# Attention phases with one-pass transposes, masks in F32R, PV of two key tiles together and a later projection of v

## The chip, the cores and the metric

The kernel runs on all 8 cores of one Trainium2 chip, each with one batch element of the input (512 rows of 128 channels); the cores do not exchange data. The metric is the device time in microseconds of the slowest core. PE is the matrix engine, PEld its weight loads, DVE, ACT and POOL the vector, scalar and general-purpose engines, SP the engine that issues most transfers.

## The reference

Eight phases follow each other on x: an attention, a feed-forward network, and so on, each with a residual and a layer norm (a0, m0, a1, f1, a2, m2, a3, m3). The three attentions that the change touches have 16 heads of 8 channels:

```python
x = _layernorm(x + _L0_attn_ref(x, ...))   # a0: layer norm first, rotary q and k, no mask
x = _layernorm(x + _L1_attn_ref(x, ...))   # a1: causal, ALiBi bias, temperature, no rotation
x = _layernorm(x + _L3_attn_ref(x, ...))   # a3: causal, rotary q and k, qkv without bias

att = jnp.einsum('bhqd,bhkd->bhqk', q, k) * scale
att = jnp.where(causal[None, None], att, -jnp.inf)
att = jax.nn.softmax(att, axis=-1)
out = jnp.einsum('bhqk,bhkd->bhqd', att, v)
```

a2 is an attention with one head of 128 channels and its own function; it uses the same mask tensors.

## The kernel before

`attention_phase` writes out one phase for all engines; `heads("a0"/"a1"/"a3", ...)` calls it. S = 512 positions are NT = 4 tiles of P = 128; the H = 16 heads are NG = 4 groups of HG = 4, each head with a slot of R = 32 rows. `q_cat` and `k_cat` hold, for each head, high and low parts of q and k (so that products in F32R, the reduced 4-byte format, add up to full precision), bias columns, and in column SHIFT of q the row maximum.

**Start of a phase.** PE transposes x, projects q and k for all tiles into banks 0 to 3, then v into bank 4 (v is written to `v_heads` by ACT, L435). DVE rotates or scales q and k of group 0, ACT, POOL and DVE write high parts, copies and low parts into `q_cat` and `k_cat`. `transpose_group(0)` then turns the keys, the queries and a second time the keys (L245, `transposes`, with the FP32 identity): ACT writes the masked keys of heads 0, 2 and 3 (L425) and the queries (L430), DVE those of head 1 from the second copy (L595). The other groups are transposed later (slots 7, 8 and 10 in a0, 6, 7 and 9 in the causal phases) and reach `k_maskT` through ACT and transfers issued by SP.

**Slots.** The rest is one loop over slots, each with one maxima fill (`max_fill`: scores of a query tile against the keys, L282, followed in the causal phases by a mask product in BF16, L306; DVE takes the row maximum, L614) and, LAG slots later, one exponential fill (`exp_fill`: scores the other way round with the shifted queries, L282; in the first two pairs of a1 with a mask product, L328; ACT takes the exponential into `probs`, L472). A pair of heads has NU = 8 fills in a0 and 6 in the causal phases. Two slots after a pair's last maximum (copied into `q_cat` by DVE, L622) PE transposes the queries again (L245, `into_turn`) and ACT copies them out (L466). `times_v(g, kt)` multiplies the probabilities of one key tile kt with v for the four heads of a group, each head in its own 32 columns of the array (L340, recorded as 8 products); `pv_at` gives its slot. In a3 and in the last pairs of a1 POOL first clears the part above the diagonal (L516). When a group is done, ACT copies the sums out (L458), PE transposes them (L245, operand `a_outT`) and DVE divides (L602, L604).

Every engine runs its list in order. PE waits before a maxima fill for the maximum of three fills ago (3 banks), before an exponential fill for the exponential that used its bank, at a pair's first exponential fill for ACT's copy of the shifted queries, and before PV for the exponentials and clearings that it reads. ACT waits for PV before it writes a slot of the ring `probs` again (RING = 16). `keep_clock_up` are products with zeros (L73).

## Time and profile before

| | us |
|---|---|
| median of 3 runs | 514.74 |
| lowest, highest | 514.3, 528.28 |
| the profiled execution | 510.58 |
| its span, slowest core (core 0) | 509.0 |
| the other cores' spans | 496.9 to 508.1 |

| engine, core 0 | busy us | share of the span |
|---|---|---|
| PE | 449.2 | 88% |
| PEld | 283.0 | 56% |
| DVE | 311.2 | 61% |
| ACT | 272.7 | 54% |
| POOL | 167.2 | 33% |

By the first and last instructions of each phase on core 0, a0 ends at about 91 us, a1 runs from 174 to 249 and a3 from 348 to 428. The starts in a timeline tell how closely work follows; the durations of products overlap, so their sum is more than the time that PE needs. A row "x4" is four instructions of one kind in one stretch, from the first start to the last end.

### The profile page before, as it was taken

The numbers are of one execution on the slowest core, as the hardware profiler recorded it, in microseconds if no ns is written. First come the engines' busy times: TensorE is split into PE (matmuls) and PEld (weight loads), VectorE is DVE, ScalarE is ACT, GpSimd is POOL, SyncE is SP. The second block draws the span as 40 slices with busy tenths as digits, with TensorE's granted clock in tenths as the row PEclk, the third lists the DMA queues.
The fourth block names the chain that finished last, engine by engine and source line by source line (L and its number), as shares of the span: only waits on it lengthen the run. The fifth ranks groups of instructions, "written<-read, shape, count | busy, mean of one in ns | idle before, by whom it ended". The sixth has DMA issues, their size and how long they took to land. (4 is left out here: it accounts for less than half of the span.)

```text
span 509.0 us, 8727 instructions; the slowest of 8 cores (496.9 to 509.0 us)
## 1 busy us (share of the span) xinstructions
PE 449.2 (88%) x2264; PEld 283.0 (56%) x2278; DVE 311.2 (61%) x633; ACT 272.7 (54%) x505; POOL 167.2 (33%) x205
## 2 busy tenths in 40 slices
PE   6899998887999799998899899688899989789993
PEld 3554544544767477554477455445666545556661
DVE  5797752749999556561542255664666515696984
ACT  2577664666766156555473332441665552846761
POOL 4500000537996020233142003421332230443770
PEclk9999999979999989999999988688888888769997
DMA  7349400000000075400000020003573000000000
GB/s 225 118 111 307 171 1 1 1 1 3 0 1 1 21 232 132 155 2 2 1 1 1 1 79 0 2 0 129 161 243 112 0 2 1 2 0 2 0 2 21
DMA packets 17206, 28.53 MB, mean 56 GB/s; under 512 B 2660, under 2 KB 14448, under 8 KB 16520
## 3 DMA queue, kind: packets, MB, share of 16 engines
q1 hardware_dynamic: 16724, 27.26, 17.2%
q10 hardware_dynamic: 436, 0.73, 0.6%
q8 instruction: 21, 0.34, 0.3%
q14 instruction: 25, 0.20, 0.1%
HBM read 15.92 MB, written 0.26 MB: 32 GB/s over the span
## 5 line engine op out<-in xcount | busy, mean ns | idle before, releaser
L614 DVE TENSOR_REDUCE a_maxima<-a_banks 128x1 f32<-128x512 f32 (+1 forms) x160 | 96.1, 634 | 45.0 <-PE a_banks L306 33.9
L472 ACT ACTIVATE a_probs<-a_banks 128x512 f32<-128x512 f32 (+2 forms) x160 | 82.5, 565 | 41.1 <-PE a_banks L282 38.0
L282 PE MATMUL a_banks<-a_k_maskT,a_qT 128*128 128x512 f32 (+1 forms) x192 | 72.5, 404 | 2.8 <-ACT a_qT L430 1.2
L282 PE MATMUL a_banks<-a_q_shiftT,a_k_maskT 128*128 128x512 f32 (+1 forms) x192 | 68.3, 399 | 5.4 <-ACT a_q_shiftT L466 4.9
L282 PEld LDWEIGHTS a_banks<-a_k_maskT,a_qT 128*128 128x128 f32 x192 | 38.3, 201 | 30.0 <-issue 28.8
L516 POOL TENSOR_SCALAR_AFFINE_SELECT a_probs<-a_probs 128x128 f32<-128x128 f32 (+1 forms) x84 | 27.7, 332 | 77.6 <-ACT a_probs L472 76.5
L1537 POOL TENSOR_TENSOR m_hid_lo<-m_gelu,m_hid_hi 128x512 fp32r<-128x512 f32 x23 | 33.1, 1453 | 35.3 <-DVE m_hid_hi L1589 21.9
L282 PEld LDWEIGHTS a_banks<-a_q_shiftT,a_k_maskT 128*128 128x128 f32 x192 | 36.1, 203 | 11.7 <-issue 10.1
L340 PE MATMUL a_banks<-a_probs,v_heads 128*32 128x512 f32 (+3 forms) x384 | 41.0, 518 | 1.2 <-POOL a_probs L516 1.2
L1011 POOL TENSOR_TENSOR m_up<-m_gate,m_up 128x512 f32<-128x512 f32 x21 | 29.2, 1392 | 9.2 <-ACT m_gate L991 9.1
L306 PE MATMUL a_banks<-mask_qk_sb,ident_b_sb 128*128 128x128 bf16 x128 | 30.0, 239 | 0.0
L1510 ACT ACTIVATE m_gelu<-m_hid_bank,m_b_sb 128x512 f32<-128x512 f32 x32 | 21.7, 684 | 13.8 <-PE m_hid_bank L702 10.6
L700 PE MATMUL m_out_bank<-m_hid_hi,m_w_hi 128*128 128x512 f32 x51 | 22.2, 434 | 6.9 <-POOL m_hid_lo L1537 3.3
L1003 POOL TENSOR_TENSOR m_w_lo<-weights,m_w_hi 128x384 fp32r<-128x384 f32 x20 | 24.2, 1217 | 10.8 <-ACT m_w_hi L941 10.8
L519 POOL TENSOR_TENSOR a_rstd<-a_var_eps,neg_half 128x4 f32<-128x4 f32 x3 | 3.1, 1024 | 71.4 <-DVE a_var_eps L63 71.4
L73 PE MATMUL a_banks<-zeros 128*128 128x512 bf16 x95 | 25.7, 408 | 0.7 <-PEq L2074 0.5
L245 PE MATMUL a_banks<-ident_sb,q_cat 128*128 128x128 f32 x144 | 23.4, 290 | 1.1 <-ACT a_qT L430 1.1
L1044 DVE TENSOR_TENSOR m_hid_lo<-m_up,m_hid_hi 128x512 fp32r<-128x512 f32 x22 | 23.6, 1082 | 0.9 <-ACT m_hid_hi L964 0.9
L602 DVE RECIPROCAL a_r_sum<-a_banks 128x16 f32<-128x16 f32 x12 | 3.0, 253 | 29.7 <-PE a_banks L245 29.7
L964 ACT ACTIVATE m_hid_hi<-m_up 128x512 fp32r<-128x512 f32 x22 | 13.9, 630 | 13.3 <-PE m_out_bank L702 11.7
L702 PE MATMUL m_out_bank<-m_hid_hi,m_w_lo 128*128 128x512 f32 x51 | 20.9, 410 | 0.0
L701 PE MATMUL m_out_bank<-m_hid_lo,m_w_hi 128*128 128x512 f32 x51 | 20.9, 409 | 0.0
(363 smaller groups left out, 967.4 us busy)
## 6 DMA issues: line engine op xcount, KB each, us to landing
a_k_maskT<-zeros SPq DMA_DIRECT2D x9, 1024.0 KB, 7.8
weights<-in_m_w SPq DMA_DIRECT2D x1, 4224.0 KB, 15.9
weights<-in_m_w SPq DMA_DIRECT2D x2, 2048.0 KB, 13.2
a_k_maskT<-a_kT SPq DMA_DIRECT2D x36, 64.0 KB, 2.0
weights<-in_f_h SPq DMA_DIRECT2D x2, 1024.0 KB, 9.8
weights<-in_m_w SPq DMA_DIRECT2D x1, 960.0 KB, 5.3
a_tables<-in_rope ACTq DMA_DIRECT2D x1, 512.0 KB
a_tables<-in_rope SPq DMA_DIRECT2D x1, 512.0 KB, 4.4
```

The lines of the kernel that those rows point to most:

```text
L73: nc.tensor.matmul(bank, const["zeros"][:, 0:P], const["zeros"][:, :], start=True, stop=True)
L245: m = nc.tensor.transpose(by_tile(bank)[:, t, :], tiles[t], ident[:, :])
L282: return nc.tensor.matmul(out, lhs, rhs, start=True, stop=not mask_follows)
L306: m = nc.tensor.matmul(bank[:, at + t * P:at + k_len[t]], ident_b[:, :], mask_qk[:, :], start=False, stop=True)
L340: m = nc.tensor.matmul(banks[R * j:R * j + R, ACC, S - lens[kt]:S], v_heads[:, kt, g * HG + j, :], probs[:, n % RING, i * lens[kt]:(i + 1) ...
L472: nc.scalar.activation(probs[:, n % RING, 0:len(some) * lens[kt]], banks[:, st_bank[n], 0:len(some) * lens[kt]], ACT.Exp, scale=exp_scale) ...
L516: nc.gpsimd.affine_select(first, first, pattern=[[0, len(some)], [1, P]], compare_op=ALU.is_ge, fill=0.0, base=0, channel_multiplier=-1).t ...
L614: V.tensor_reduce(maxima[pair % 2][:, t, first:first + len(some)], banks[:, S1[n % 3], 0:len(some) * k_len[t]].rearrange("p (j k) -> p j k ...
L1003: nc.gpsimd.tensor_tensor(w_parts[1][:, k % WRING, :], raw[:, k, :], w_parts[0][:, k % WRING, :], ALU.subtract).then_inc(w_lo_pool, 1)
L1011: nc.gpsimd.tensor_tensor(up[k % RING][:, :], gate[k % RING][:, :], up[k % RING][:, :], ALU.mult).then_inc(gated_done, 1)
L1044: V.tensor_tensor(hid[k % HRING][1][:, :], up[k % RING][:, :], hid[k % HRING][0][:, :], ALU.subtract).then_inc(hid_lo, 1)
L1537: nc.gpsimd.tensor_tensor(lo[:, :], gelu[i][:, :], hi[:, :], ALU.subtract).then_inc(lo_by_pool, 1)
```

## The change

- `transposes` takes the F32R form, with an identity converted to F32R (`ident_r`, written by DVE ahead of a0), where the source is `q_cat` or `k_cat`; x, the sums and the heads stay FP32.
- The mask and its identity are F32R instead of BF16.
- `times_v(g, c)` takes two key tiles, (0, 1) or (2, 3), after the last exponential of both; the ring has 18 slots instead of 16.
- v is projected one tile at a time behind the maxima fills of slots 1 to 4. ACT writes `v_heads` after the last copies of q and k.
- The second transpose of group 0's keys is gone: ACT masks heads 0 and 1 one after the other, and DVE copies the queries of group 0.
- `x_in` of a0 shares a buffer with `x_plus_bias`. The fills carry a list of blocks instead of one tile and its heads (`masked_on_dve` is false for every fill, so the fills hold what they held).

```diff
-        def last_exp(g, kt):
-            return max(n for n, (pair, at, _) in enumerate(EXP) if (pair // 2, at) == (g, kt))
+        CHUNKS = ((0, 1), (2, 3))
+
+        def last_exp(g, c):
+            return max(n for n, (pair, blocks) in enumerate(EXP)
+                       if pair // 2 == g and any(kt in CHUNKS[c] for kt, _, _ in blocks))
+        VALUES_AT = tuple(range(1, 1 + NT))
-        RING = 16
+        RING = 18
...
-        pv_at = {(g, kt): last_exp(g, kt) + (6 if last_exp(g, kt) + 3 >= TAIL else 4 if causal else 3)
-                 for g in range(NG) for kt in range(NT)}
+        pv_at = {(g, c): last_exp(g, c) + (6 if last_exp(g, c) + 3 >= TAIL else 4 if causal else 3)
+                 for g in range(NG) for c in range(len(CHUNKS))}
...
+                one_pass = tiles[0].dtype == F32R
                 for t in range(NT):
-                    m = nc.tensor.transpose(by_tile(bank)[:, t, :], tiles[t], ident[:, :])
+                    to = by_tile(bank)[:, t, :]
+                    m = (nc.tensor.transpose(to.bitcast(F32R), tiles[t], const["ident_r"][:, :]) if one_pass else
+                         nc.tensor.transpose(to, tiles[t], ident[:, :]))
...
-                if g == 0:
-                    transposes(K_COPY_BANK, stacked(k_cat, g), k_copy_psum)
...
-                if kt == 0:
+                if c == 0:
                     pe.wait_ge(*((outT_ready, g) if g else (kT_ready, NG - 1)))
-                for n, (pair, at, some) in enumerate(EXP):
-                    for i, j in enumerate(some if (pair // 2, at) == (g, kt) else ()):
-                        m = nc.tensor.matmul(banks[R * j:R * j + R, ACC, S - lens[kt]:S], v_heads[:, kt, g * HG + j, :],
...
+                for kt in CHUNKS[c]:
+                    for n, (pair, blocks) in enumerate(EXP):
+                        for tile, j, at in blocks if pair // 2 == g else ():
+                            if tile == kt:
+                                m = nc.tensor.matmul(banks[R * j:R * j + R, ACC, S - lens[kt]:S],
...
+                if slot in VALUES_AT:
+                    project_values(slot - VALUES_AT[0])
...
-            mask_keys(0).then_inc(masked_by_act, 1)
-            queries_out(0)
+            for j in (0, 1):
+                mask_keys(j).then_inc(masked_by_act, 1)
...
-            dve.wait_ge(k_copy_psum, 1)
-            V.tensor_scalar(k_maskT[0][:, 1, :], banks[:, K_COPY_BANK, :], head_mask[:, 1:2], None,
-                            ALU.mult).then_inc(masked_by_dve, 1)
+            dve.wait_ge(qT_psum, 1)
+            V.tensor_copy(qT[0][:, :], banks[:, Q_BANK[0], :]).then_inc(first_qT_ready, 1)
...
-        const = {n: sb(n + "_sb", [P, P], BF16) for n in ("ident_b", "mask_qk")}
+        const = {n: sb(n + "_sb", [P, P], F32R) for n in ("ident_b", "mask_qk")}
+        const["ident_r"] = sb("ident_r", [P, P], F32R)
...
+                nc.vector.tensor_copy(const["ident_r"][:, :], const["ident"][:, :])
```

The instructions of PE at the start of a1, before: the projections of q and k (128x256), of v (128x128, each with its bias product), zeros, then group 0's transposes and the first scores.

```order
L355 MATMUL a_banks<-a_w_qkv,a_xT 128x256 x4
L358 MATMUL a_banks<-a_b_parts,ones_row 128x256 x4
L355 MATMUL a_banks<-a_w_qkv,a_xT 128x128
L358 MATMUL a_banks<-a_b_parts,ones_row 128x128
...
L73 MATMUL a_banks<-zeros 128x512
L245 MATMUL a_banks<-ident_sb,k_cat 128x128 x4
L245 MATMUL a_banks<-ident_sb,q_cat 128x128 x4
L245 MATMUL a_banks<-ident_sb,k_cat 128x128 x4
L73 MATMUL a_banks<-zeros 128x512
L282 MATMUL a_banks<-a_k_maskT,a_qT 128x512
```

The same place of the changed kernel:

```order
L374 MATMUL a_banks<-a_w_qkv,a_xT 128x256 x4
L377 MATMUL a_banks<-a_b_parts,ones_row 128x256 x4
L73 MATMUL a_banks<-zeros 128x512
L263 MATMUL a_banks<-ident_r,k_cat 128x128 x4
L263 MATMUL a_banks<-ident_r,q_cat 128x128 x4
L73 MATMUL a_banks<-zeros 128x512
L298 MATMUL a_banks<-a_k_maskT,a_qT 128x512
L322 MATMUL a_banks<-mask_qk_sb,ident_b_sb 128x128
L298 MATMUL a_banks<-a_k_maskT,a_qT 128x384
L322 MATMUL a_banks<-mask_qk_sb,ident_b_sb 128x128
L374 MATMUL a_banks<-a_w_qkv,a_xT 128x128
L377 MATMUL a_banks<-a_b_parts,ones_row 128x128
```

v's products have moved behind the scores of slots 1 to 4, and four transposes are gone.

The instructions of PE in a0 where group 0's probabilities are multiplied with v (L340), before:

```order
L340 MATMUL a_banks<-a_probs,v_heads 32x512 x4
L282 MATMUL a_banks<-a_k_maskT,a_qT 128x512
L282 MATMUL a_banks<-a_q_shiftT,a_k_maskT 128x512
L282 MATMUL a_banks<-a_k_maskT,a_qT 128x512
L245 MATMUL a_banks<-ident_sb,q_cat 128x128 x4
L282 MATMUL a_banks<-a_q_shiftT,a_k_maskT 128x512
L340 MATMUL a_banks<-a_probs,v_heads 32x512 x4
L282 MATMUL a_banks<-a_k_maskT,a_qT 128x512
```

The same place of the changed kernel (L358 is PV, L263 the transposes):

```order
L263 MATMUL a_banks<-ident_r,q_cat 128x128 x4
L298 MATMUL a_banks<-a_q_shiftT,a_k_maskT 128x512
L358 MATMUL a_banks<-a_probs,v_heads 32x512 x8
L298 MATMUL a_banks<-a_k_maskT,a_qT 128x512
L298 MATMUL a_banks<-a_q_shiftT,a_k_maskT 128x512
L298 MATMUL a_banks<-a_k_maskT,a_qT 128x512
```

The first block stood two slots ahead of the transposes of the shifted queries and now stands behind them, with the second tile's.

## Rows read from the trace of the kernel before

**Rows 1.** Windows, core 0: stretch, its length, busy us per engine (instructions), TensorE clock
```profile
28.00:80.00 52.00, 50.04 (x271) 26.39 (x275) 35.38 (x66) 38.13 (x75) 0.53 (x2) 1.00 0.47 141
190.00:243.00 53.00, 47.74 (x382) 30.66 (x382) 26.25 (x55) 31.43 (x64) 11.91 (x36) 1.00 0.25 71
366.00:419.00 53.00, 49.07 (x344) 30.75 (x342) 25.54 (x52) 30.95 (x62) 15.78 (x48) 0.81 0.28 92
```

**Rows 2.** Timeline of PE in a0: start us, duration us, engine, line, operation, count
```profile
54.68 1.06 PE L340 MATMUL a_banks<-a_probs,v_heads 128*32 128x512 f32 x8
...
56.80 1.06 PE L340 MATMUL a_banks<-a_probs,v_heads 128*32 128x512 f32 x8
...
76.88 1.41 PE L282 MATMUL a_banks<-a_q_shiftT,a_k_maskT 128*128 128x512 f32 x5
78.22 3.64 PE L340 MATMUL a_banks<-a_probs,v_heads 128*32 128x512 f32 x32
```

**Rows 3.** Timeline of PE in a1, scores (L282) and masks (L306)
```profile
212.31 0.23 PE L306 MATMUL a_banks<-mask_qk_sb,ident_b_sb 128*128 128x128 bf16 x1
212.35 0.42 PE L282 MATMUL a_banks<-a_q_shiftT,a_k_maskT 128*128 128x384 f32 x1
212.61 0.34 PE L282 MATMUL a_banks<-a_k_maskT,a_qT 128*128 128x384 f32 x1
212.79 0.23 PE L306 MATMUL a_banks<-mask_qk_sb,ident_b_sb 128*128 128x128 bf16 x1
```

**Rows 4.** Timeline of PE in a0, four transposes between scores
```profile
62.27 0.62 PE L245 MATMUL a_banks<-ident_sb,a_outT 128*128 128x128 f32 x4
62.65 0.48 PE L282 MATMUL a_banks<-a_k_maskT,a_qT 128*128 128x512 f32 x1
62.97 0.40 PE L282 MATMUL a_banks<-a_q_shiftT,a_k_maskT 128*128 128x512 f32 x1
```

**Rows 5.** Timeline of ACT at the end of a3
```profile
413.36 2.98 ACT L472 ACTIVATE a_probs<-a_banks 128x256 f32<-128x256 f32 x7
```

**Rows 6.** Timeline of the weight loads in a1
```profile
213.73 0.30 PEld L282 LDWEIGHTS a_banks<-a_q_shiftT,a_k_maskT 128*128 128x128 f32 x2
```

**Rows 7.** Weight loads by line and shape, 195 to 243 us (a1): count, busy us, mean ns
```profile
L282 PEld LDWEIGHTS a_banks<-a_q_shiftT,a_k_maskT 128*128 128x128 f32 x63 | 11.3, 196 | 1.9 <-issue 1.7
...
L306 PEld LDWEIGHTS a_banks<-mask_qk_sb,ident_b_sb 128*128 128x128 bf16 x49 | 4.7, 96 | 4.4 <-issue 1.9
...
L245 PEld LDWEIGHTS a_banks<-ident_sb,q_cat 128*128 128x128 f32 x28 | 3.0, 141 | 0.2 <-issue 0.2
```

**Rows 8.** The same view, 365 to 420 us (a3)
```profile
L282 PEld LDWEIGHTS a_banks<-a_q_shiftT,a_k_maskT 128*128 128x128 f32 x64 | 12.8, 225 | 3.1 <-issue 3.0
...
L245 PEld LDWEIGHTS a_banks<-ident_sb,q_cat 128*128 128x128 f32 x36 | 4.4, 155 | 0.8 <-issue 0.8
```

**Rows 9.** Timeline of the start of a1, PE and DVE
```profile
178.47 0.49 PE L355 MATMUL a_banks<-a_w_qkv,a_xT 128*128 128x128 f32 x2
...
180.31 0.28 DVE L589 TENSOR_TENSOR k_cat<-a_qk_rot,k_cat 128x128 f32<-128x128 f32 x1
...
181.16 0.61 PE L73 MATMUL a_banks<-zeros 128*128 128x512 bf16 x1
...
184.53 0.49 PE L282 MATMUL a_banks<-a_k_maskT,a_qT 128*128 128x512 f32 x1 [0.20 <-issue]
...
187.56 0.47 PE L282 MATMUL a_banks<-a_k_maskT,a_qT 128*128 128x512 f32 x1
```

**Rows 10.** Windows, core 0, at the transposes of group 0 in a1
```profile
181.00:184.30 3.30, 3.30 (x14) 2.79 (x15) 0.00 (x0) 2.01 (x4) 0.00 (x0) 0.52 1.05 344
```

**Rows 11.** Timeline of PE in a0, scores of slots 3 to 7
```profile
20.45 2.86 PE L282 MATMUL a_banks<-a_k_maskT,a_qT 128*128 128x512 f32 x5 [0.48 <-DVE a_maxima L614]
```

**Rows 12.** Timeline of a0, DVE's copy of the maxima and PE's transposes
```profile
65.15 0.18 DVE L622 COPY q_cat<-a_maxima 128x8 f32<-128x8 f32 x1
...
66.02 0.60 PE L245 MATMUL a_banks<-ident_sb,q_cat 128*128 128x128 f32 x4
```

More of the change, by code:

```diff
@@ L135, in attention_phase @@
         x_plus_bias = sb("x_plus_bias", [P, NT, D])
+        x_in = x_plus_bias if pre_norm else x_sb
         qk_rot = sb("qk_rot", [P, NT, 2, D])
@@ L214, in masked_on_pe, with masked_on_dve @@
             return causal and alibi and EXP[n][0] < 2
+        FIRST_OF_HEAD_1 = min(n for n in range(NU) if any(j == 1 for _, j, _ in MAX[n][1]))
+        def masked_on_dve(n):
+            return causal and False and len(MAX[n][1]) > 1
         CLEARED = [n for n in range(NF) if causal and not masked_on_pe(n)]
@@ L300, in max_fill @@
                 bank = banks[:, S1[n % 3], :]
-                for i, j in enumerate(some):
-                    at = i * k_len[t]
+                for t, j, at in blocks:
+                    on_pe = causal and not masked_on_dve(n)
                     m = scores(bank[:, at:at + k_len[t]], j, False, g, qT[g], slice(t * P, (t + 1) * P),
-                               slice(0, k_len[t]), mask_follows=causal)
-                    if causal:
+                               slice(0, k_len[t]), mask_follows=on_pe)
+                    if on_pe:
                         m = nc.tensor.matmul(bank[:, at + t * P:at + k_len[t]], ident_b[:, :], mask_qk[:, :],
@@ L310, in exp_fill @@
             def exp_fill(n):
-                pair, kt, some = EXP[n]
+                pair, blocks = EXP[n]
                 g = pair // 2
@@ L320, in exp_fill @@
                 else:
-                    pe.wait_ge(qT_ready, NG)
-                for i, j in enumerate(some):
-                    at = i * lens[kt]
+                    pe.wait_ge(qT_ready, NG - 1)
+                for kt, j, at in blocks:
                     bank = banks[:, st_bank[n], at:at + lens[kt]]
@@ L367, in _, with project_values @@
             m.then_inc(qk_psum, 1)
-            for t in range(NT):
+            def project_values(t):
                 m = project(t, values, by_tile(V_BANK)[:, t, :])
@@ L389, in _ @@
                 for g in range(NG):
-                    for kt in range(NT):
-                        if n == pv_at[g, kt]:
-                            times_v(g, kt)
+                    for c in range(len(CHUNKS)):
+                        if n == pv_at[g, c]:
+                            times_v(g, c)
                     if n == back_at[g]:
@@ L467, in _ @@
                 if n < NF:
-                    _, kt, some = EXP[n]
+                    width = sum(lens[kt] for kt, _, _ in EXP[n][1])
                     act.wait_ge(st_psum, n + 1)
@@ L621, in _ @@
                         dve.wait_ge(qs_psum, pair)
-                    V.tensor_copy(q_cat[:, :, heads_here, SHIFT], maxima[pair % 2][:, :, :]).then_inc(shift_ready, 1)
+                    V.tensor_copy(q_cat[:, :, heads_here, SHIFT].bitcast(F32R), maxima[pair % 2][:, :, :]).then_inc(shift_ready, 1)
                 for done in range(NG):
```

120 lines of the change are left out of this document (67 added, 53 removed).

## The prediction

> **What bounds the kernel now.** I read the busy time by stretch first, since the change touches three of the eight phases only: the attention phases a0, a1 and a3. In the steady part of each, PE is busy for 50.04 of 52, 47.74 of 53 and 49.07 of 53 us, while DVE has 25 to 35 us and ACT 31 to 38 [rows 1]. So PE sets the pace of the slots, and what is saved on PE there is saved in time, until a wait of PE for DVE or ACT takes its place. I then took the price of each kind of PE work as the distance between starts in the timeline (the durations overlap).
>
> - A plain score of 512 columns: five take 1.41 us and one 0.48 [rows 2, 4], so (1.41 - 0.48) / 4 = 0.233 us each; I use 0.235.
> - A causal mask: in a1 it starts at 212.31 and the next score at 212.35, but that score (384 columns) holds PE 0.26 us, until 212.61, where the next one of 384 holds it 0.18, until 212.79 [rows 3]. A mask costs 0.04 + 0.08 = 0.12 us.
> - A PV block of one key tile in a0: 54.68 to 56.80 is 2.12 us with four scores in it, so 2.12 - 4 x 0.235 = 1.18 us. Sixteen recorded products (two blocks) would be 2.36; at the end of a0, where four blocks stand together, 32 take 3.64 us, about 0.85 a block with 0.24 over once [rows 2]. Each isolated block thus pays about 0.335 us for going into the narrow products and out again.
> - Four transposes of 128 columns: 62.27 to 62.65, and the score behind them holds PE 0.32 instead of 0.235: 0.38 + 0.32 - 0.235 = 0.465 together, between 0.11 and 0.12 us each [rows 4].
>
> **PV of two key tiles together.** In each phase groups 0 to 2 have four isolated blocks each, group 3's stand together already. Twelve blocks become six: 18 entries less, 18 x 0.335 = -6.0 us. In the last group the first half must now wait for the second key tile's exponentials. In a3 ACT's last seven run back to back, 2.98 us or 0.43 each [rows 5], and PE is there before them: the new release lies two exponentials later, of which about one is not hidden: 0.5 us in a1 and a3, 0.2 in a0 (where the scores end later), +1.2 us. The wait on a half's last exponential stands as far behind it as that on the tile did, so nothing else is queued behind it; the ring of 18 covers the later release of slots.
>
> **One-pass transposes.** Per phase 14 groups of four remain in the slots (8 for the shifted queries, 6 for keys and queries of groups 1 to 3); the third four of group 0 is dropped. No row shows an F32R transpose. Bounds: no gain (0.11 us each), or the time of 128 columns, 0.235 - 0.18 = 0.055 us [rows 2, 3]. Back-to-back F32R products of 128 columns stand 0.11 us apart, by their weight loads: two loads take 0.30 where one takes 0.19 [rows 6]. That speaks against a gain. But a transpose's load is another kind: 141 ns against 196 for a score's [rows 7]; at the granted clock of 0.81 in a3 they are 155 and 225 [rows 8]. What scales with the clock is 14 / 0.23 = 61 ns of the one and 29 / 0.23 = 126 ns of the other. So today's 0.11 us is two passes of the moving identity, and with one pass the load of about 0.06 is next. I take 0.06: 0.2 us per four. The shifted queries are on the path, 24 x 0.2 = -4.8 us; the other 18 fours lie in slots where PE also waits for ACT and DMA, I take half, -1.8. The same cycles are longer at 0.81: another -0.6 in a3.
> The Trainium skill (TensorE: Matmul & The Clock Gate, PE-mode transpose) says that a transpose's time is mostly the engine's access latency to SBUF. If that also held for transposes in a row there would be nothing to win; the trace has four in 0.62 us [rows 4], with steps of 0.116 that is 0.27 for one alone, so latency is overlapped here, and by the rows the gain stands, by the rule it would be nil.
>
> **Masks in F32R.** 128 in the maxima and 16 in a1's exponentials. Now 0.12 us. In F32R the switch of format goes (0.08), and the weight load is no longer the short one: 96 ns against 196 [rows 7]. From the 0.11 us of two F32R products in a row [rows 6], a mask costs 0.11: -0.01 each, about -1 us. Bounds: 0.06 us (only its columns), -9 us; or the longer load wholly exposed, 0.12 + 0.10, +14 us.
> The Trainium skill (same page, Weight-path perf modes) states that fast weight load exists for types narrower than FP32 and brings nothing for 4-byte ones. The trace agrees by the 96 against 196 ns, and this speaks against the edit. It is a rival below.
>
> **v in slots 1 to 4.** In a1 v's products run from 178.47 to 181.16, 2.69 us, DVE's low parts are ready at 180.59, and the first score starts at 184.53 [rows 9]. Without v the transposes start 0.9 us earlier, there are 8 instead of 12 of them, and they are shorter; the copy of the queries goes to DVE, idle then. Half of that stretch runs at a clock of 0.52, near 1.2 GHz [rows 10]. I put the first score 2.0 us earlier. The 2.7 us of v must then fit between scores: between 184.53 and 187.56 PE has the six fills of pair 0, with scores and masks at the prices above 2.2 us of work, so 0.8 us of room (it waits for DVE's maxima). I take +1.6, since the maxima, not PE, end this chain: -0.4 for a1. In a0 DVE's rotation ends at the same time as before, so only the dropped transposes and the second mask help, -0.7; five fills take 2.86 us there for 5 x 0.235 of work [rows 11], in all some 2.1 us of room for 2.7 of v, +0.6. In a3, without a bias and with PE idle for DVE anyway, -0.6 and +1.2 (v between F32R scores pays for the switches). Sum +0.1 us.
> The converted identity is one more DVE copy ahead of a0's first barrier: +0.2.
>
> **What a0 gives back.** There PV now sits in slots 10 and 14 of 16. In slot 10 PE needs the maxima of slot 7: DVE's copy of them starts at 65.15 and takes 0.18, PE comes for it at 66.02 [rows 12], after a block of 1.18 us in slot 8 that has moved. Without it PE would be there at 64.84 and wait 0.5 us. Late next are then PE's exponential fills; ACT is waiting already. Three groups and the start of the fourth, 3.3 x 0.5 = +1.7 us.
>
> **Sum.** -6.0 + 1.2 - 4.8 - 1.8 - 0.6 - 1.0 + 0.1 + 0.2 + 1.7 = -11.0 us. The profiled execution took 510.58 us (its span is 509.0), so 499.6. The median of the runs is 514.74, 1.008 times the profiled one: 503.7.
>
> **Rivals.**
> 1. *The transposes stay at 0.11 us.* Speaks for it: [rows 6]. Then 7.2 us and some 0.4 of the starts are missing: -3.4, 507.2, or 511.3 at the median.
> 2. *PE waits instead.* The shifted queries go PE, ACT, PE, and DVE's 35 us in a0 leave little room; if half of what PE saves becomes waiting, -5.5 us, 505.1, or 509.2 at the median. Against it: in a1 and a3 DVE and ACT have 40 to 50% free [rows 1].
> 3. *Masks cost only their columns, and the fours of groups 1 to 3 count whole:* -8 and -1.8 more, 489.8, or 493.8 at the median.
> 4. *The clock.* In a0 and a1 PE now pauses before group 0's transposes, about 2 us; the trace shows a fall to 0.52 for 3.3 us at this place in a1 though PE was busy [rows 10]. v and the first scores at half speed cost up to 1.6 us in each of two phases: -7.8, 502.8, or 506.9 at the median.
> The skill's page (the HAM clock gate) has the clock halved after idle time and restored by activity; here that would be the same 3 us.
> 5. *Slower: the masks' weight load is exposed.* Place: each of 144 masks, price 0.10 us by [rows 7], +14.4 in place of -1.0. With the rest as forecast: 510.58 - 10.0 + 14.4 = 515.0, 519.2 at the median; with rival 1 too, 526.9. It decides from 10.0 / 144 = 0.07 us a mask. Against it: a load can run under the score ahead of it, 0.235 us for 512 columns.
>
> **From this to the numbers.** Chances: forecast 0.40, rival 1 0.22, rival 2 0.10, rival 3 0.13, rival 4 0.07, rival 5 0.08 (0.03 of it with rival 1). A measurement of this kernel tells about 2% from no change, that is 504.4 and 525.0. My own line lies just beyond: of the forecast two thirds fall below 504.4, all of rival 3, little of the others: faster 0.43; slower 0.05; same 0.52. The range leaves out the best of rival 3 and the worst of rival 5: 494 to 513.
>
> **What would show it.** Right: q_cat's transposes some 0.06 us apart (0.45 us for a four instead of 0.62); 18 PV entries fewer, 16 products in about 1.9 us; masks and scores of 384 at about 0.29 us the pair; a0's steady part some 2 us shorter, a1's 4, a3's 4 to 5. Wrong: transposes still 0.11 apart; weight loads back to back under the masks; PE waiting for DVE or ACT by 5 us more than now.

## The result, and the profile after

The changed kernel is slower: 531.27 us median of 4 runs (530.07 to 538.37) against 520.24 for the kernel before on the same chip (514.3 to 528.28). Runs of either kernel come in a faster and a slower state, and a ratio compares the fast runs only: here it is 1.032 (95% interval 1.025 to 1.038). On two other chips the ratio was 1.015 (1.010 to 1.021) and 1.019 (1.015 to 1.023). The forecast was 503.7 us with 494 to 513 as its range, faster or the same. The page's head and its row of granted clocks:

```profile
span 528.6 us, 8653 instructions; the slowest of 8 cores (508.2 to 528.6 us)
...
PE 466.9 (88%) x2266; PEld 311.5 (59%) x2266; DVE 306.2 (58%) x634; ACT 272.8 (52%) x505; POOL 163.8 (31%) x205
...
PEclk9689999977888875888899998877788888869997
```

PE is busy for 467 us instead of 449 although it has less to do, and the clock row has a 6 in the second slice (a0 from 13 us on). The granted clock in stretches on core 6 (columns as in [rows 1]):

```profile
16.50:29.50 13.00, 11.75 (x43) 8.88 (x43) 7.73 (x16) 5.88 (x11) 6.50 (x5) 0.50 0.05 16
...
208.00:266.00 58.00, 52.71 (x384) 40.12 (x383) 26.31 (x55) 32.44 (x65) 11.81 (x36) 0.81 0.21 64
```

and on core 0:

```profile
187.00:210.00 23.00, 21.67 (x92) 18.71 (x91) 9.38 (x17) 10.23 (x20) 3.19 (x3) 0.50 0.45 136
211.00:234.00 23.00, 22.41 (x191) 17.58 (x191) 14.56 (x31) 14.38 (x29) 5.18 (x16) 1.00 0.21 87
```

A clock of 0.50 is the lower of the engine's two levels, 1.2 instead of 2.4 GHz. In these 23 us of a1 PE gets through 92 products, in the next 23 through 191. The kernel before had 0.50 for some 3.3 us at this place in a1 [rows 10], and in a0 on five of its eight cores. The changed one has it for between 13 and 14 us in a0 on every core and for 13 to 24 us in a1. Besides there are long stretches at 0.81 on some cores of both kernels, as the row of 208 to 266 us shows (before: 298 to 457 us on cores 0, 1, 6 and 7). On the first chip the slowest cores of the changed kernel had two of them, which is why that ratio is the largest; the two cores without one spanned 508.2 and 509.3 us.

This is the start of a0 on core 6, with the pause (a stretch in which PE waits) and the first slots:

```profile
14.24 0.39 PE L73 MATMUL a_banks<-zeros 128*128 128x512 bf16 x1
17.15 0.72 PE L263 MATMUL a_banks<-ident_r,k_cat 128*128 128x128 f32 x4 [2.52 <-DVE k_cat L612]
17.67 0.71 PE L263 MATMUL a_banks<-ident_r,q_cat 128*128 128x128 f32 x4
18.18 0.65 PE L73 MATMUL a_banks<-zeros 128*128 128x512 bf16 x1
19.43 1.19 PE L298 MATMUL a_banks<-a_k_maskT,a_qT 128*128 128x512 f32 x2 [0.60 <-ACT a_k_maskT L449]
20.42 0.63 PE L374 MATMUL a_banks<-a_w_qkv,a_xT 128*128 128x128 f32 x2
20.98 0.47 PE L377 MATMUL a_banks<-a_b_parts,ones_row 2*128 2x128 f32 x1
21.38 0.80 PE L298 MATMUL a_banks<-a_k_maskT,a_qT 128*128 128x512 f32 x1
...
22.93 0.80 PE L298 MATMUL a_banks<-a_k_maskT,a_qT 128*128 128x512 f32 x1
```

PE idles for 2.52 us, transposes, idles again for 0.60 us until ACT has masked the keys, and then takes 1.55 us for each slot with a tile of v (21.38 to 22.93). In a1 the pause is 1.87 us on core 0. The 13.00 us at 0.50 of core 6 hold 1.25 us of idle time, which is the end of the first pause and the second one: behind them PE is busy without a break, and the clock stays low. Before, on a core whose clock fell at the same place (core 1), v's products filled the time of the pause and there was no gap up to the third maxima fill:

```profile
16.30 0.32 PE L358 MATMUL a_banks<-a_b_parts,ones_row 2*128 2x128 f32 x1
16.55 0.44 PE L73 MATMUL a_banks<-zeros 128*128 128x512 bf16 x1
16.78 1.08 PE L245 MATMUL a_banks<-ident_sb,k_cat 128*128 128x128 f32 x4
17.66 1.06 PE L245 MATMUL a_banks<-ident_sb,q_cat 128*128 128x128 f32 x4
18.51 1.06 PE L245 MATMUL a_banks<-ident_sb,k_cat 128*128 128x128 f32 x4
19.36 0.63 PE L73 MATMUL a_banks<-zeros 128*128 128x512 bf16 x1
19.77 1.12 PE L282 MATMUL a_banks<-a_k_maskT,a_qT 128*128 128x512 f32 x3
```

So in the kernel before the clock fell although PE had no pause there. On this core the third four of transposes covered ACT's masking time, and the clock was at 1.00 again by 20.5 us. On the three cores without a fall the transposes were short and PE waited 0.5 to 0.8 us behind them, without harm.

Away from the starts, at full clock, the prices can be read. On core 0 in a1 (to be held against [rows 3, 4]):

```profile
225.19 0.39 PE L298 MATMUL a_banks<-a_q_shiftT,a_k_maskT 128*128 128x384 f32 x1
225.42 0.39 PE L298 MATMUL a_banks<-a_k_maskT,a_qT 128*128 128x512 f32 x1
225.65 0.22 PE L322 MATMUL a_banks<-mask_qk_sb,ident_b_sb 128*128 128x128 f32 x1
225.70 0.48 PE L263 MATMUL a_banks<-ident_r,q_cat 128*128 128x128 f32 x4
226.02 0.47 PE L298 MATMUL a_banks<-a_q_shiftT,a_k_maskT 128*128 128x256 f32 x2
```

The same place on core 2 of the kernel before:

```profile
212.93 0.23 PE L306 MATMUL a_banks<-mask_qk_sb,ident_b_sb 128*128 128x128 bf16 x1
213.00 0.60 PE L245 MATMUL a_banks<-ident_sb,q_cat 128*128 128x128 f32 x4
213.36 0.48 PE L282 MATMUL a_banks<-a_q_shiftT,a_k_maskT 128*128 128x256 f32 x2
```

A four of one-pass transposes takes 0.32 us to the next product instead of 0.36. The weight loads, core 0, 211 to 240 us, by line (columns: count, busy us, mean ns, idle before):

```profile
L322 PEld LDWEIGHTS a_banks<-mask_qk_sb,ident_b_sb 128*128 128x128 f32 x43 | 8.2, 190 | 0.3
...
L263 PEld LDWEIGHTS a_banks<-ident_r,q_cat 128*128 128x128 f32 x20 | 2.0, 140 | 0.2
```

The mask's load went from 96 to 190 ns, as rival 5 had it, the transpose's stayed at 140 [rows 7].

To set clock and work apart I cut each attention phase in four at marks that every trace has: the start of the first maxima reduction, that of the 17th, the end of the last exponential, the end of the phase. At a clock of 1.00 a stage repeats within 0.05 us from core to core and chip to chip, so single traces can be compared:

| us, cores at full clock | before | changed | pause filled | + FP32 transposes |
|---|---|---|---|---|
| a0 to the 1st maximum | 19.6 | 19.9 to 21.9 * | 19.26 | 19.52 |
| a0 first 16 | 11.72 | 15.4 to 16.0 * | 11.64 | 12.09 |
| a0 middle / end | 49.06 / 11.04 | 48.83 / 11.64 | 48.86 / 11.64 | 49.00 / 11.04 ** |
| a1 to the 1st maximum | 11.14 (clock 0.85) | 9.6 to 12.4 * | 9.50 | 9.75 |
| a1 first 16 | 14.19 | 19.9 to 23.6 * | 15.49 | 15.96 |
| a1 middle / end | 39.11 / 11.05 | 36.66 / 11.83 | 36.65 / 11.82 | 37.26 / 11.05 ** |
| a3 to the 1st maximum | 9.57 | 9.20 | 9.19 | 9.56 |
| a3 first 16 | 13.87 | 14.1 to 17.6 * | 13.80 | 14.00 |
| a3 middle / end | 38.25 / 11.05 | 35.75 / 11.83 | 35.76 / 11.82 | 36.38 / 11.05 ** |

(A core at full clock in the stage is taken for each cell; its other stages may be slower. * clock partly at 0.50 or 0.81 on every core, all cores given. ** this version has single tiles in the last group. The last two columns are "the pause filled" and the version with FP32 transposes of "versions meant to beat both" below.)

With the clock up, the stages are 4.2 us shorter in all (all stages of the version with the pause filled less those of before). Of that 1.6 us lie in the start of a1, where the kernel before itself had 3.4 us at 0.50, so that part is not all work saved. The first 16 maxima of a0 and a1 give away about 4 and 4 to 8 us by the clock.

### The profile page after: what moved, and what is told of

Read it like the earlier page. It is cut to its first block and busy times, and to the rows that moved or that the text cites. A ratio compares the mean times of both kernels' runs of the same rounds, so it can differ in the third digit from the quotient of the medians.

```text
span 528.6 us, 8653 instructions; the slowest of 8 cores (508.2 to 528.6 us)
## 1 busy us (share of the span) xinstructions
PE 466.9 (88%) x2266; PEld 311.5 (59%) x2266; DVE 306.2 (58%) x634; ACT 272.8 (52%) x505; POOL 163.8 (31%) x205
## 5 line engine op out<-in xcount | busy, mean ns | idle before, releaser
L298 PE MATMUL a_banks<-a_k_maskT,a_qT 128*128 128x512 f32 (+1 forms) x192 | 79.5, 431 | 2.6 <-ACT a_k_maskT L449 1.8
L298 PEld LDWEIGHTS a_banks<-a_k_maskT,a_qT 128*128 128x128 f32 x192 | 42.1, 221 | 19.8 <-issue 17.6
L1570 POOL TENSOR_TENSOR m_hid_lo<-m_gelu,m_hid_hi 128x512 fp32r<-128x512 f32 x23 | 32.8, 1439 | 36.1 <-DVE m_hid_hi L1622 21.9
L358 PE MATMUL a_banks<-a_probs,v_heads 128*32 128x512 f32 (+3 forms) x384 | 39.3, 536 | 2.8 <-ACT a_probs L496 2.8
L322 PE MATMUL a_banks<-mask_qk_sb,ident_b_sb 128*128 128x128 f32 x128 | 33.0, 262 | 0.0
L322 PEld LDWEIGHTS a_banks<-mask_qk_sb,ident_b_sb 128*128 128x128 f32 x128 | 30.0, 234 | 0.8
L73 PE MATMUL a_banks<-zeros 128*128 128x512 bf16 x100 | 29.0, 429 | 1.0 <-PEq L2108 0.9
L733 PE MATMUL m_out_bank<-m_hid_hi,m_w_hi 128*128 128x512 f32 x51 | 23.6, 463 | 5.7 <-POOL m_hid_lo L1570 3.3
L1036 POOL TENSOR_TENSOR m_w_lo<-weights,m_w_hi 128x384 fp32r<-128x384 f32 x20 | 21.8, 1098 | 10.8 <-ACT m_w_hi L974 10.8
L358 PEld LDWEIGHTS a_banks<-a_probs,v_heads 128*32 128x32 f32 x384 | 11.4, 116 | 22.4 <-issue 20.7
L735 PE MATMUL m_out_bank<-m_hid_hi,m_w_lo 128*128 128x512 f32 x51 | 22.3, 437 | 0.0
```

Of the source, the lines that this page charges most:

```text
L73: nc.tensor.matmul(bank, const["zeros"][:, 0:P], const["zeros"][:, :], start=True, stop=True)
L298: return nc.tensor.matmul(out, lhs, rhs, start=True, stop=not mask_follows)
L322: m = nc.tensor.matmul(bank[:, at + t * P:at + k_len[t]], ident_b[:, :], mask_qk[:, :], start=False, stop=True)
L358: m = nc.tensor.matmul(banks[R * j:R * j + R, ACC, S - lens[kt]:S], v_heads[:, kt, g * HG + j, :], probs[:, n % RING, at:at + lens[kt]], s ...
L733: nc.tensor.matmul(out, wh[at_w], xh[at_x], start=start, stop=False)
L1570: nc.gpsimd.tensor_tensor(lo[:, :], gelu[i][:, :], hi[:, :], ALU.subtract).then_inc(lo_by_pool, 1)
```

## The experiments

Stage times are from cores without a 0.81 stretch in the stage. Beside the ratio, or in its place where too few runs could be compared, the spans of single cores are given: "quiet cores" are those with a mean clock above 0.925, and their median over all runs of a kernel is given. On the chip of "zeros behind", "third four" and the first ratio of the last version no run of the kernel before was free of a 0.81 stretch, so there the quiet cores say more than the ratio. For the kernel before it is 499.3, 499.4, 498.6 and 499.3 us on the four chips used after the first.

**v ahead again**

```diff
+            for t in range(NT):
+                project_values(t)
             keep_clock_up(nc, banks[:, IDLE_BANK, :], const, 1)
             transpose_group(0)
...
-                if slot in VALUES_AT:
-                    project_values(slot - VALUES_AT[0])
```

> The changed kernel with v projected ahead of group 0's transposes again, all tiles at once, as before; one-pass transposes, F32R masks and PV of two key tiles stay. Theory A (v's products between the first maxima, behind a pause of PE, are what leaves the clock at 0.50 for 13 us in a0 and 14 to 24 us in a1): the low stretch is at most 4 us in each phase, the first 16 maxima of a0 take about 12 us again instead of 15.4, those of a1 are 5 to 8 us shorter, and the time falls by 9 to 12 us, to 1.00 to 1.01 times the kernel before. Theory B (the F32R transposes or F32R masks hold the clock down): the low stretches stay at 13 us and more, the time stays at 1.03. Theory C (the pause alone, without v's products): here the pause is filled as well, so A and C agree.

Measured: ratio 0.9956 (0.991 to 1.0001), quiet cores 498.3. The time came out at or just below what theory A had, the clock did not. On core 3:

```profile
17.00:27.00 10.00, 9.31 (x37) 6.40 (x37) 7.61 (x13) 6.63 (x13) 6.51 (x5) 0.50 0.04 11
```

Ten us at 0.50, yet the first 16 maxima of a0 took 12.2 to 13.0 us on most cores, not 15.4. The timeline of PE on core 3 says why:

```profile
16.44 0.32 PE L377 MATMUL a_banks<-a_b_parts,ones_row 2*128 2x128 f32 x1
16.70 0.45 PE L73 MATMUL a_banks<-zeros 128*128 128x512 bf16 x1
16.92 0.72 PE L263 MATMUL a_banks<-ident_r,k_cat 128*128 128x128 f32 x4
...
19.20 4.86 PE L298 MATMUL a_banks<-a_k_maskT,a_qT 128*128 128x512 f32 x8 [0.60 <-ACT a_k_maskT L449]
```

DVE in the same stretch and core:

```profile
20.07 4.28 DVE L643 TENSOR_REDUCE a_maxima<-a_banks 128x1 f32<-128x512 f32 x7 [1.12 <-PE a_banks L298]
```

And DVE on core 6 of the changed kernel:

```profile
22.28 0.69 DVE L643 TENSOR_REDUCE a_maxima<-a_banks 128x1 f32<-128x512 f32 x1 [0.69 <-PE a_banks L298]
23.83 0.69 DVE L643 TENSOR_REDUCE a_maxima<-a_banks 128x1 f32<-128x512 f32 x1 [0.86 <-PE a_banks L298]
```

With nothing between the scores DVE reduces without a break (4.28 / 7 = 0.61 us each), even at half clock: PE is not what these slots wait for. With v between them a slot is 1.55 us of PE, and DVE idles 0.86 of it. The price of a low clock depends on who sets the pace.

Two more things stand in these rows. There is no pause of 2.5 us here, as v's products fill it, and the clock fell all the same, on this core just as the transposes began; so filling the time with v's products is not enough. On four of its cores the fall came 2 to 5 us later. And eight scores of 512 columns, 0.6 us apart, went by at 0.50 without bringing it back.

**The pause filled**

```diff
-            keep_clock_up(nc, banks[:, IDLE_BANK, :], const, 1)
+            keep_clock_up(nc, banks[:, IDLE_BANK, :], const, 12)
             transpose_group(0)
```

> The changed kernel with twelve products with zeros instead of one ahead of group 0's transposes, so that PE is busy through the 2.5 us in which it waits for DVE's low parts; v stays behind the first maxima. Theory C (the pause of 2.5 us lowers the clock, the rest follows from it): no fall at 16 us or at 186 us, low stretches under 4 us, the time falls by 9 to 12 us. Theory A in its strict form (v's products themselves, narrow and with the two-row bias products, hold it down): the fall comes some us later, once v's products have begun, and the low stretch is still about 10 us; the time falls by at most 3 us. Theory B: as A in its strict form, low stretch in a1 still beyond v's products.

Measured: quiet cores 496.8, the one run free of a 0.81 stretch 500.96. Theory C holds. The timeline of PE on core 3:

```profile
13.86 2.76 PE L73 MATMUL a_banks<-zeros 128*128 128x512 bf16 x12
16.76 0.51 PE L263 MATMUL a_banks<-ident_r,k_cat 128*128 128x128 f32 x4
```

The stretch behind it:

```profile
17.00:30.00 13.00, 11.80 (x71) 8.78 (x69) 11.21 (x20) 9.94 (x20) 6.54 (x5) 1.00 0.14 33
```

71 products in 13 us where the changed kernel has 43, at 1.00. Later falls remain: on three cores 0.50 for 6.8 us in a1's slots 8 to 16, on four in a3.

**v moved in the kernel before**

```diff
-            for t in range(NT):
-                m = project(t, values, by_tile(V_BANK)[:, t, :])
...
+                if 1 <= slot <= NT:
+                    m = project(slot - 1, values, by_tile(V_BANK)[:, slot - 1, :])
```

> The kernel before with one part of the change alone: v projected one tile at a time behind the maxima of slots 1 to 4, and its copy to v_heads behind the last copies of q and k. Masks stay BF16, transposes FP32, PV as before, the second transpose of group 0's keys stays. Theory A: the low stretches of 13 us and more appear in a0 and a1 here too, the time rises by 8 to 12 us, 1.02 times the kernel before. Theory B: no long low stretch, the time within 1 per cent of the kernel before.

Measured: quiet cores 501.3, the one run free of a 0.81 stretch 504.53. Theory A falls: the same pause, the same v, and a low stretch of 3.4 us on most cores (6.8 on two, none on one in a0). The timeline of PE on core 5:

```profile
17.02 1.09 PE L245 MATMUL a_banks<-ident_sb,k_cat 128*128 128x128 f32 x4 [2.52 <-DVE k_cat L590]
17.90 1.06 PE L245 MATMUL a_banks<-ident_sb,q_cat 128*128 128x128 f32 x4
18.75 1.06 PE L245 MATMUL a_banks<-ident_sb,k_cat 128*128 128x128 f32 x4
...
20.02 0.75 PE L282 MATMUL a_banks<-a_k_maskT,a_qT 128*128 128x512 f32 x2
```

The stretch behind it:

```profile
20.00:33.00 13.00, 12.32 (x66) 9.24 (x65) 11.21 (x20) 9.57 (x19) 4.71 (x4) 1.00 0.19 44
```

After the pause PE has no gap here. At full clock v among the slots costs 12.30 - 11.72 = 0.6 us in a0's first 16 maxima and 16.2 - 14.2 = 2.0 in a1's, where the forecast had 0.6 and 1.6. In a3, where it had 1.2, the cores at full clock took 13.7 to 14.1 us against 13.87: next to nothing.

**Masks in BF16 again**

```diff
-        const = {n: sb(n + "_sb", [P, P], F32R) for n in ("ident_b", "mask_qk")}
+        const = {n: sb(n + "_sb", [P, P], BF16) for n in ("ident_b", "mask_qk")}
```

> The changed kernel with masks and their identity in BF16 again. Theory A: a0, which has no mask, keeps its 13 us at 0.50 and a1 at least 10 us; the time is within 3 us of the changed kernel. Theory B in the form that F32R masks hold the clock down: a1's low stretch shrinks to under 5 us, a0's stays, the time falls by 5 to 8 us. By the forecast's price a mask costs 0.12 instead of 0.11 us, 1 us in all, which would not be seen.

Measured: 1.018 (1.009 to 1.027), quiet cores 505.0; 0.50 for 13 to 14 us in a1 on all cores and for 10 to 14 in a0. The middles are 36.67 and 35.75 us, with F32R masks 36.66 and 35.75. The masks' format moves neither the clock nor the work.

**The changed kernel on other chips**

> The changed kernel once more, unaltered, beside the kernels of this group, so that all of them have it on the same chip. Expected as measured first: 1.02 to 1.035 times the kernel before; the granted clock at 0.50 for about 13 us from 16 us on in a0 on every core, and for 13 to 24 us from 186 us on in a1; cores without a stretch at 0.81 span 504 to 509 us, 6 to 9 more than such cores of the kernel before.

Measured: 1.015 (1.010 to 1.021), quiet cores 505.9, 6.5 more than before.

> The changed kernel unaltered, five rounds, to see what the long stretches at 0.81 add to the 7 to 8 us that the half clock explains. Measured so far: 1.032 times the kernel before on one chip, where every run had cores with two stretches of 160 us at 0.81 (span 527 to 530, mean clock 0.845), and 1.015 on another, where no undisturbed run had one. If the second stretch is the change's doing, the changed kernel has cores at a mean clock of 0.84 to 0.85 in most runs here too while the kernel before has them at 0.91 to 0.97, and the ratio is 1.03; if it is the chip's, both kernels show the same number of stretches and the ratio is 1.010 to 1.020.

Measured: 1.019 (1.015 to 1.023), quiet cores 506.2, 6.9 more. By their mean clocks, 10 of 56 cores had a stretch at 0.81 against 4 of 96 of the kernel before, none of them two, and always two neighbouring cores together. So the clock at 0.50 makes 1.015 to 1.019; the rest of the first ratio is most likely the second 0.81 stretch there, at about 8 us a stretch. Whether the changed kernel draws such stretches more often I can't tell from these counts.

**FP32 transposes again**

```diff
-                return [cat[:, t, heads_of(g), :].rearrange("p j r -> p (j r)").bitcast(F32R) for t in range(NT)]
+                return [cat[:, t, heads_of(g), :].rearrange("p j r -> p (j r)") for t in range(NT)]
```

> The changed kernel with the transposes of q_cat and k_cat in FP32 again (four of them for keys and four for queries of group 0, so the third four stays dropped); v behind the first maxima, F32R masks, PV of two tiles and the pause of 2.5 us stay. Moving v alone did not keep the clock down, and putting v back did not bring it up, so theory D: one-pass transposes (with fewer products in all) do not bring the clock back once the pause has lowered it. D expects the fall at 16 us still, but low stretches of 3 to 7 us instead of 13, and 6 to 9 us less than the changed kernel. Theory E (it is the dropped third four of 12 transposes that used to bring the clock back): still 10 us and more at 0.50 in a0 and a1. For the direct price: if a one-pass transpose saves 0.05 us each, as forecast, the middle of a1 and a3 is 1.5 us slower here; if rival 1 of the forecast is right, nothing.

Measured: 1.024 (1.021 to 1.026), quiet cores 508.9. Theory D falls and theory E (the third four used to bring the clock back) stands: 0.50 for 13 us and more in a0 and a1 on nearly all cores. In a0, up to the 16th maximum, this version differs from v moved alone by the third four of transposes and what goes with it (ACT masks head 1, DVE copies the queries), and by little else: the masks are not used there and PV comes later. One has 13 to 14 us at 0.50 on seven of eight cores, the other 3.4 on most. The middles are 48.99, 37.27 and 36.38 us, so one-pass transposes save 0.2, 0.6 and 0.6.

**One-pass transposes alone, and the third four dropped alone**, each in the kernel before:

> The kernel before with one part of the change alone: one-pass transposes of queries and keys (the third four of group 0 included). v stays ahead of them. Theory D: in a0 or a1 or both the clock stays at 0.50 for 10 us and more after it has fallen, on most cores, where the kernel before has 3.4 us. Theory E: low stretches of at most 4 us. Direct price by the forecast: the middle of a1 and a3 about 1.5 us shorter each at full clock; by rival 1: unchanged within 0.3 us.

> The kernel before with one part of the change alone: the second transpose of group 0's keys is gone, ACT masks heads 0 and 1 and DVE copies the queries. v ahead, transposes FP32, masks BF16, PV one tile at a time. Theory F: where the clock falls at 16 us it stays at 0.50 for 7 to 13 us in a0 or a1, against 3.4 us in the kernel before, and the first 16 maxima take longer on those cores; the middle and the end of each phase are as in the kernel before (a1 39.1 us from the 17th to the last maxima, tail 11.1). If dropping it costs nothing: low stretches of 3.4 us.

Measured, one run of each. One-pass alone: a1's middle 38.56 for 39.11; low stretches of 6 to 10 us on some cores in a0 or a1, of 3.4 or none on others. Third four dropped alone: four cores had no fall in a0's start, one had 10 us of it, a1 had 3.4 us everywhere; middle 39.09. The 7 to 13 us that theory F expected of the third four came on that one core only. Each part makes the stretch longer sometimes; neither does so on all cores, and neither costs as much. With v still ahead, dropping the third four does little; with v moved, it makes 13 us out of 3.4 in a0 (the experiment above).

**Zeros behind the transposes**

```diff
             pe.wait_ge(projection_read, 1)
-            keep_clock_up(nc, banks[:, S1[0], :], const, 1)
+            keep_clock_up(nc, banks[:, S1[0], :], const, 9)
```

> The changed kernel with nine products with zeros instead of one behind group 0's transposes, ahead of the first score; the pause of 2.5 us ahead of the transposes stays. Theory F: the clock falls in the pause, as in the kernel before on most cores, and it comes back only after PE has been full for some us; in the kernel before the twelve transposes did that (16.8 to 20.0 us without a gap), in the changed one eight shorter ones are followed by a second gap of 0.6 us (PE waits for ACT's masked keys) and then by v's short products, and it stays low. F expects the fall at 16 us still, the clock back within 4 to 7 us in a0 and a1 (nine products at half speed take 3.8 us), and quiet cores 2 to 5 us shorter than the changed kernel's. A theory by which what stands between the maxima (v, F32R products) holds the clock down whatever comes ahead: 13 us as before, and quiet cores 3 us longer in all for the zeros.

Measured: 1.007 (1.002 to 1.012), quiet cores 503.6. The timeline of PE on core 4, where the pause is still there:

```profile
16.87 0.51 PE L263 MATMUL a_banks<-ident_r,k_cat 128*128 128x128 f32 x4 [2.52 <-DVE k_cat L612]
17.22 0.70 PE L263 MATMUL a_banks<-ident_r,q_cat 128*128 128x128 f32 x4
17.81 1.86 PE L73 MATMUL a_banks<-zeros 128*128 128x512 bf16 x4
19.89 1.41 PE L73 MATMUL a_banks<-zeros 128*128 128x512 bf16 x4 [0.22 <-issue]
```

The two stretches, by the clock:

```profile
17.00:20.50 3.50, 3.28 (x14) 1.74 (x15) 1.35 (x3) 2.06 (x4) 1.81 (x1) 0.54 0.01 3
20.50:33.00 12.50, 11.81 (x68) 8.71 (x65) 10.30 (x17) 8.45 (x18) 4.71 (x4) 0.99 0.15 33
```

Theory F holds here: the fall comes at the pause, and the clock is back as the zeros end (on two cores of eight 3.4 us later), with v, F32R masks and one-pass transposes all in place. (One of the nine zeros is missing from the trace.) First 16 maxima 11.63 to 11.94 and 15.54 us; about 2 us are lost ahead of the first maximum of each phase, for the zeros.

**The third four kept as unread work**

```diff
                 transposes(Q_BANK[g], stacked(q_cat, g), qT_psum)
+                if g == 0:
+                    for t in range(NT):
+                        nc.tensor.transpose(by_tile(IDLE_BANK)[:, t, :], k_cat[:, t, heads_of(g), :].rearrange("p j r -> p (j r)"), ident[:, :])
```

> The changed kernel with the third four put back as work that nobody reads: PE transposes group 0's keys once more in FP32 into an unused bank, behind the queries. It takes no wait away and adds 0.5 us of PE at full clock, 0.9 at half, most of it in the gap of 0.6 us before the first score. Theory F: low stretches of 3 to 7 us in a0 and a1 instead of 13 to 24, quiet cores 2 to 6 us under the changed kernel's 502 to 509. If the third four is not what brought the clock back: 13 us as before and quiet cores 0.3 us longer per phase.

Measured: quiet cores 501.8. In a0 cores 0, 4, 6 and 7 have their first 16 maxima in 11.7 to 12.0 us, cores 1, 2, 3 and 5 in 15.4 to 16.2, out of the same instructions. PE on core 0:

```profile
18.34 1.07 PE L293 MATMUL a_banks<-ident_sb,k_cat 128*128 128x128 f32 x4
19.20 0.63 PE L73 MATMUL a_banks<-zeros 128*128 128x512 bf16 x1
19.59 1.13 PE L301 MATMUL a_banks<-a_k_maskT,a_qT 128*128 128x512 f32 x2
```

Core 5 has the same rows 0.27 us earlier. In a1 all cores have 3.4 us at 0.50 at the start and 6.8 later, where the changed kernel has 13 to 24. The extra four closes the gap, and then the clock comes back on half of the cores. What decides between them is open: the rows of cores 0 and 5 differ by a fraction of a microsecond in where the fall lies.

**Versions meant to beat both**

```diff
-        CHUNKS = ((0, 1), (2, 3))
+        CHUNKS = {g: ((0, 1), (2, 3)) if g < NG - 1 else ((0,), (1,), (2,), (3,)) for g in range(NG)}
...
-            keep_clock_up(nc, banks[:, IDLE_BANK, :], const, 1)
+            keep_clock_up(nc, banks[:, IDLE_BANK, :], const, 12)
             transpose_group(0)
```

> A version meant to beat both: the changed kernel with twelve products with zeros through the pause, FP32 transposes, and the PV of the last group one key tile at a time as before. From the traces so far: the pause filled leaves no low stretch in a0 and a1 (quiet cores 497 us instead of 504 to 508), the last group's tail gets back 0.6 us in a0 and 0.9 us in a1 and a3. If one-pass transposes save nothing, quiet cores span 494 to 496 us against 499 of the kernel before, 0.985 to 0.995 times it. If they save what was forecast, 3 us more.

Measured with FP32 transposes: quiet cores 494.0.

> The same version as the filled one with FP32 transposes, but with the change's one-pass transposes: twelve zeros through the pause, PV of two tiles for groups 0 to 2 and single tiles in the last group. From the pair measured so far a phase's middle is 0.3 us (a0) and 0.6 to 0.7 us (a1, a3) shorter with them: quiet cores without a low stretch 1.6 us under the FP32 one's 491 to 497. Against it: with one-pass transposes three cores of eight had 0.50 for 6.8 us in a1 and others in a3, at the slots with three fours, worth 3 us each; then both versions come out the same within 1 us.

> The version with the filled pause, one-pass transposes and single tiles in the last group once more, for its interval beside the same runs of the kernel before: 0.980 to 0.990 times it, cores without a stretch at 0.81 between 488 and 494 us. If stretches at 0.81 follow from a busier PE, they are more frequent here than in the kernel before, and the ratio comes near 1.00; otherwise as measured, 0.984.

Measured with one-pass transposes: 0.984 (0.977 to 0.992) on one chip, 0.987 (0.984 to 0.989) on another, quiet cores 493.0 and 491.3 against 498.6 and 499.3. Without a 0.81 stretch three runs took 495.99 to 497.58 us where the kernel before took 502.27 to 503.95. With FP32 transposes the three phases have 1.1 us more in the first 16 maxima and 1.4 in the middles. What single tiles in the last group give back is seen at the end of a3. PE in the changed kernel, core 1:

```profile
416.98 2.36 PE L358 MATMUL a_banks<-a_probs,v_heads 128*32 128x512 f32 x32 [1.40 <-ACT a_probs L496]
```

PE in this version, core 2 (first of the two chips):

```profile
402.17 2.36 PE L358 MATMUL a_banks<-a_probs,v_heads 128*32 128x512 f32 x32 [0.64 <-POOL a_probs L539]
```

PE waits 1.40 us for the second tile's exponentials where it waits 0.64 us for one tile (its clearing by POOL), and everything behind it ends 0.78 us later (11.83 against 11.05).

## Why the prediction was wrong

**The sum without the clock: -4.2 us instead of -11.0.** By its terms:

| term | forecast | measured at full clock |
|---|---|---|
| PV of two tiles, with what a0 gives back | -6.0 + 1.7 | 0.0, -1.8, -1.8 in the middles = -3.6 (FP32 transposes again less third four dropped alone; in the middles these differ by PV and the masks' format) |
| wait in the last group | +1.2 | 0.60 + 0.78 + 0.78 = +2.2 |
| one-pass transposes | -7.2 | -1.4 in the middles, -1.1 in the first 16, -0.9 ahead = -3.4 |
| masks | -1.0 | 0.0 |
| v in the slots, third four | +0.1 | +0.8 (pause filled with FP32 transposes against before, first two stages) |
| sum with ident_r | -11.0 | -4.0, ident_r not seen |

- PV was nearly right in size, in a1 and a3 and in all. What a0 gives back, the most speculative term, came too: a0's middle did not move at all by PV (49.00 and 48.99). There PE's idle time grew from 1.6 to 2.8 us between the kernel before and the version with the pause filled, so the gain did turn into waiting. That it waits in slot 10 for DVE's copy, as the prediction has it, no run was made to show.
- The tail was mis-sized by 1.0: in a1 and a3 not one but about two exponentials are exposed (0.78 us at 0.43 each), in a0 0.6 us instead of 0.2.
- The transposes were the most mis-sized term of the sum. I took 0.06 us as the next limit, by scaling a load's duration between two clocks; the trace shows starts 0.087 us apart (three steps from 55.021 to 55.281 us on core 0) where FP32 has 0.108, and behind a one-pass four the next score starts 0.09 us after the last transpose, behind an FP32 one 0.03. A four saves 0.04 us in the rows above and 0.07 on average (3.4 us over 48 fours), not 0.2. It is neither rival 1 (nothing) nor the forecast.
- Masks came as forecast by the pair: 0.29 us for mask and score of 384. Rival 5 fell, though its row was right: the load is 190 ns long now, but the product behind a mask starts 0.06 us after it, so nearly all of the load is hidden.
- v at full clock cost what was said in a0, 0.4 more in a1 and almost nothing of the 1.2 in a3.

**The clock: about +11 us where the sum had nothing and rival 4 up to 3.2, at a chance of 0.07.** This is the step that failed. Rival 4 named the place, the pause of 2 us (2.52 measured in a0, 1.87 in a1) and the half speed of v and the first scores; what it had wrong is the duration, as I carried over the 3.3 us of [rows 10] to the changed kernel. In the kernel before those 3.3 us were filled without a gap by twelve transposes. The change takes away four of them, makes the others shorter, lets PE idle again for 0.60 us behind them, and puts v's 128-column and two-row products into the slots after that. The clock then stayed at 0.50 for 13 to 24 us.

No part alone does this: v moved alone leaves mostly 3.4 us, one-pass transposes or the third four dropped alone about 10 at most. Nor does taking one-pass transposes or F32R masks back undo it (13 us and more remain). Everything but v moved (v ahead again) leaves 3 to 10 us in a0. There it takes v moved and the third four dropped together: the one leaves a pause ahead of the transposes, the other one behind them. With zeros through the first, or zeros behind the transposes that close the second, the long stretch does not come. On a quiet core the clock costs about 11 us against the sum of the stages: the span is 6.9 us more than before, though the stages at full clock are 4.2 shorter. How much of the missing rise is the 0.60 us, how much the missing products and how much what v puts behind them is not separated: the zeros and the extra four change more than one of these.

The Trainium skill (TensorE: Matmul & The Clock Gate, HAM oscillation) describes a kernel that is sent back to half rate by each of its waits for a transfer. The changed kernel's traces agree in that a wait of PE stands where the clock falls; but they show one fall and then no rise for 13 to 24 us, in a0 for 10 us behind the last wait, with PE at work throughout.

**Why it costs so much.** Against the 11.72 us of the kernel before, v among the slots at full clock costs 0.6 us in a0 (v moved alone), half clock without v in the slots 0.5 to 1.3 on most cores (v ahead again), both together 3.7 to 4.3. At full clock a slot with v takes PE 0.90 us (21.17 to 22.07 on core 5 of v moved alone), not much over DVE's 0.61 to 0.69; at half clock it takes 1.55. Four such slots make 4 x (1.55 - 0.90) = 2.6 us. The rest is in part that the low stretch lasts longer with v in the slots. The two costs together are more than their sum.

## What to carry to other kernels

Before moving work out of a stretch ahead of a wait, look at the granted clock there and at what PE does from the wait to the next full stretch: work that looks like waste (a redundant transpose, products ahead of time) may be what brings the clock back. Price every moved instruction at half clock as well, against the engine that sets the pace. Where PE must wait at such a place, products with zeros through the wait are cheap for what they give (here some 9 us, quiet cores of 496.8 against 505.9 and 506.2 on other chips), and a merge that saves switches in the middle of a pipeline should be left out in its last round.

## What the runs showed of the hardware

- At a granted clock of 0.50 PE stayed for up to 24 us though it was busy for 21.67 of 23.00 us. It stayed there while v's products, masks and scores of 128 to 512 columns followed each other, and in v ahead again while eight scores of 512 columns went by 0.6 us apart. Behind nine products with zeros in a row it was back.
- The fall ahead of group 0's transposes came with a pause of 2.52 us (changed kernel, on every core) and also without one, behind v's 128-column and two-row products (five of eight cores of the kernel before). Through twelve products with zeros of 512 columns it did not come on any core.
- Twelve FP32 transposes in a row were followed by the clock's rise, behind v's products in the kernel before and behind a pause of 2.52 us in v moved alone. The Trainium skill (TensorE: Matmul & The Clock Gate, PE-mode transpose) says that transposes do not count as activity of PE in the same way and that full rate does not come with them; these rows do not bear that out.
- Beside the two levels there are stretches at 0.81. One lasts about 160 us and costs 8 us in a3 (72.7 against 80.8 us in the kernel before, cores 2 and 0). In every trace it came to two neighbouring cores together (0 and 1, 2 and 3, 4 and 5, or 6 and 7), also while the other two of the same die had none, and it came at different phases.
- An F32R product of 128 columns after an F32R score costs as much as a BF16 one with its change of format (0.06 + 0.23 us against 0.04 + 0.26 for mask and score of 384).
